# Layer 1's norms and projection in one block, by halves of the tokens, its weights fetched during layer 0's experts

## The diff under test

The first norm's function goes, and with it two of the three blocks. A new `project1` takes each tile through both norms, transposes it, and projects the tokens in two halves of 512: q and k (now split products as well), four tiles of values, two linears, and then the same for the second half. ScalarE takes part in the second norm (`xhat`). Gamma and beta arrive as columns. The weights live in a new object, loaded behind expert block 7 and split by ScalarE in steps 12 to 15 of the experts' loop and by GpSimd after its last gather.

```diff
-def norm_tiles(nc, tag, sems, x, scale, shift, h, mv, eps_col, hT=None, ident=None, loads=None, next_stats=None):
...
 def experts0(...):
             def _(sp):
                 for b in range(load.RING, NSB):
                     load(sp, b, b % load.RING)
+                    if b == load.RING + 3:
+                        pw.load(sp)
...
             @block.scalar
...
+                    if 12 <= b < 16:
+                        k, cols = pw.part(b - 12)
+                        act.wait_ge(pw.w_loaded, 16)
+                        act.activation(pw.hi[:, k, cols], pw.w[:, k, cols], ACT.Copy).then_inc(pw.hi_done, 1)
...
             @block.gpsimd
...
+                for n in range(4):
+                    k, cols = pw.part(n)
+                    pool.wait_ge(pw.hi_done, n + 1)
+                    pool.tensor_tensor(pw.lo[:, k, cols], pw.w[:, k, cols], pw.hi[:, k, cols], ALU.subtract).then_inc(pw.lo_done, 1)
...
+class ProjectWeights1:
+        cols = 6 * QK1 + 2 * EXP1
+        self.w = sb("expand", [P, KD, cols])
+        self.hi, self.lo = sb("expand_hi", [P, KD, cols], F32R), sb("expand_lo", [P, KD, cols], F32R)
+        self.pm, self.bias, self.ln_cols = sb("pm", [P, 1]), sb("bias", [P, T]), sb("ln_cols", [P, 2, KD])
...
+    def load(self, sp):
+        sp.dma_start(self.w[:], self.src["expand_t"]).then_inc(self.w_loaded, 16)
+        sp.dma_start(self.pm[:], self.src["pos_mult"].to_broadcast([P, 1])).then_inc(self.rest_loaded, 16)
+        sp.dma_start(self.ln_cols[:], self.src["ln_cols"]).then_inc(self.rest_loaded, 16)
+        sp.dma_start(self.bias[:], self.src["rel"]).then_inc(self.rest_loaded, 16)
+
+    def part(self, n):
+        k, half = n // 2, n % 2
+        cols = self.w.shape[2] // 2
+        return k, slice(half * cols, (half + 1) * cols)
...
+def project1(nc, norm_sems, x_res, scale, shift, stats, mv, eps_col, ident, pw, hm, qT, kT, value, catT, mask_b):
...
+            @block.vector
...
+                def shifted(t):
+                    if t >= 6:
+                        dve.wait_ge(hm_done, t - 5)
+                    dve.scalar_tensor_tensor(z[t % 6][:], x_res[:, t, :], mv[:, t, 0:1], scale, ALU.subtract, ALU.mult).then_inc(z_done, 1)
+
+                def normed(t):
+                    dve.wait_ge(z_done, t + 1)
+                    dve.scalar_tensor_tensor(hm[:, t, :], z[t % 6][:], rstd2[:, t:t + 1], shift, ALU.mult, ALU.add).then_inc(hm_done, 1)
+                    dve.wait_ge(hm_done, t + 1)
+                    tile_stats(dve, norm_sems, norm3, hm[:, t, :], stats, mv2, t)
...
+                def low(c):
+                    dve.wait_ge(h_hi_done, c + 1)
+                    dve.tensor_tensor(h_lo[:, :, half(c)], hT[:, :, half(c)], h_hi[:, :, half(c)], ALU.subtract).then_inc(h_lo_done, 1)
...
+                dve.wait_ge(pw.rest_loaded, 48)
+                for t in range(4):
+                    shifted(t)
...
+                normed(0)
+                normed(1)
+                normed(2)
+                factors(0)
+                normed(3)
+                shifted(4)
+                factors(1)
+                shifted(5)
+                fold(0)
+                fold(1)
+                normed(4)
+                fold(2)
+                fold(3)
+                normed(5)
+                low(0)
+                factors(2)
+                shifted(6)
+                normed(6)
+                shifted(7)
+                normed(7)
+                fold(4)
+                factors(3)
+                fold(5)
...
+                fold(6)
+                fold(7)
+                low(1)
+                qk_rest(0)
+                values(0)
...
+                linears(0)
+                qk_rest(1)
+                values(1)
+                linears(1)
...
+            @block.scalar
...
+                deviation(0)
+                deviation(1)
+                scaled(0)
+                scaled(1)
+                for t in range(4):
+                    fold(t)
+                high(0)
+                deviation(2)
+                scaled(2)
+                deviation(3)
+                fold(4)
+                fold(5)
+                scaled(3)
+                fold(6)
+                fold(7)
+                high(1)
+                qk_high(0)
+                act.wait_ge(pos_abs, 1)
+                act.activation(pos_e[:, 1:2], pos_e[:, 0:1], ACT.Exp).then_inc(pos_ln, 1)
+                act.wait_ge(pos_ln, 1)
+                act.activation(pos_l[:], pos_e[:, 1:2], ACT.Ln, bias=1.0).then_inc(pos_ln, 1)
+                value_gates(0)
+                linear_gates(0)
+                qk_high(1)
+                value_gates(1)
+                linear_gates(1)
...
             @block.tensor
...
+                def qk(j, c):
+                    product(qk_bank(j, c)[0:3 * QK1, :], (pw.hi, pw.lo), slice(3 * j * QK1, 3 * (j + 1) * QK1),
+                            (h_hi, h_lo), half(c)).then_inc(qk_ready, 1)
...
+                for t in range(4):
+                    turn(t)
+                pe.wait_ge(pw.lo_done, 4)
+                pe.wait_ge(h_lo_done, 1)
+                qk(0, 0)
+                qk(1, 0)
+                turn(4)
+                for t in range(HT):
+                    values(t)
+                    if t < HT - 1:
+                        turn(HT + 1 + t)
+                pe.wait_ge(qk_copied, 2)
+                linear(0, 0)
+                pe.wait_ge(v_done, 2)
+                linear(0, 1)
+                pe.wait_ge(h_lo_done, 2)
+                pe.wait_ge(v_done, 4)
+                qk(0, 1)
+                qk(1, 1)
+                for t in range(HT, NT):
+                    values(t)
+                pe.wait_ge(qk_copied, 4)
+                linear(1, 0)
+                linear(1, 1)
```

More of the change, by code:

```diff
@@ L124, in __init__ @@
             nc.alloc_semaphore("ln_" + n) for n in ("stats", "mv", "std", "rstd", "z", "h", "turned", "copied", "copied_k1", "cols"))
-        self.norms = self.turns = self.folded = self.tiled = 0
+        self.norms = self.turns = self.folded = self.tiled = self.inside = 0
 def tile_stats(dve, sems, norm, x_t, stats, mv, t):
@@ L227, in _ @@
                 for t in range(NT):
-                    pe.wait_ge(sems.h, norms * NT + t + 1)
+                    pe.wait_ge(sems.h, (norms - sems.inside) * NT + t + 1)
                     if t >= 2:
@@ L922, in __call__, with experts0 @@
         sp.dma_start(self.w_dn[i][:], self.src["w_dn0"][:, bass.ds(b * EPB, EPB)]).then_inc(self.w_ready[i], 16)
-def experts0(nc, src, load, norm_sems, stats, mv, h_rows, place, info, slot_c, own, posT, mod1, gate, x_res):
+def experts0(nc, src, load, pw, norm_sems, stats, mv, h_rows, place, info, slot_c, own, posT, mod1, gate, x_res):
     with ExitStack() as ctx:
@@ L1140, in _, with __init__, sb @@
                     pool.tensor_tensor(x, x, part[:, q], ALU.add).then_inc(added, 1)
-def project1(nc, w_loaded, pos_loaded, w, pm, hT, qT, kT, value, catT, bias, mask_b):
-    VAL, PRE = EXP1 - D, EXP1
+class ProjectWeights1:
+    def __init__(self, nc, ctx, src):
+        def sb(name, shape, dt=F32):
+            return ctx.enter_context(nc.sbuf_tensor(name, shape, dt))
+        self.src = src
+        cols = 6 * QK1 + 2 * EXP1
+        self.w = sb("expand", [P, KD, cols])
+        self.hi, self.lo = sb("expand_hi", [P, KD, cols], F32R), sb("expand_lo", [P, KD, cols], F32R)
+        self.pm, self.bias, self.ln_cols = sb("pm", [P, 1]), sb("bias", [P, T]), sb("ln_cols", [P, 2, KD])
+        self.w_loaded, self.rest_loaded, self.hi_done, self.lo_done = (
+            nc.alloc_semaphore("w1p_" + n) for n in ("w_loaded", "rest_loaded", "hi_done", "lo_done"))
+    def load(self, sp):
[8 more added lines that the diff above has]
+def project1(nc, norm_sems, x_res, scale, shift, stats, mv, eps_col, ident, pw, hm, qT, kT, value, catT, mask_b):
+    VAL, PRE = 6 * QK1 + EXP1 - D, EXP1
+    LIN = 6 * QK1
+    HT = NT // 2
     with ExitStack() as ctx:
@@ L1157, in sem @@
             return nc.alloc_semaphore("p1_" + n)
+        z = [sb(f"p1_z{i}", [P, D]) for i in range(6)]
+        xhat = [sb(f"p1_xhat{i}", [P, D]) for i in range(4)]
+        mv2, std2, rstd2 = sb("mv2", [P, NT, 2]), sb("p1_std2", [P, NT]), sb("p1_rstd2", [P, NT])
+        std3, rstd3, nmr3 = sb("p1_std3", [P, NT]), sb("p1_rstd3", [P, NT]), sb("p1_nmr3", [P, NT])
+        hT = sb("h2T", [P, KD, T])
         gate_v = [sb(f"gate_v{i}", [P, D]) for i in range(2)]
@@ L1161, in project1 @@
         pos_e, pos_l, pos_s = sb("pos_e", [P, 2]), sb("pos_l", [P, 1]), sb("pos_s", [P, 2])
+        h_hi, h_lo = sb("h2_hi", [P, KD, T], F32R), sb("h2_lo", [P, KD, T], F32R)
         ps = [ctx.enter_context(nc.psum_tensor(f"p1_ps{i}", [P, 512], F32)) for i in range(8)]
-        h_hi, h_lo = sb("h2_hi", [P, KD, T], F32R), sb("h2_lo", [P, KD, T], F32R)
-        w_hi, w_lo = sb("expand_hi", [P, KD, 2 * EXP1], F32R), sb("expand_lo", [P, KD, 2 * EXP1], F32R)
-        w_v = w[:, :, 6 * QK1:]
```

(209 more changed lines are left out.)

6 lines of the change are left out of this document (3 added, 3 removed).

## What the kernel has to compute

```python
x = x + gb * _L0_ffn_ref(h, ...)                      # 64 experts, 8 per token
...
h = _layernorm(x, axis=-1) * (1 + ca) + sa            # first norm, modulated
x = x + ga * _L1_attn_ref(h, ...)

def _L1_attn_ref(x, ln_gamma, ln_beta, expand, project, pos_mult):
    mu = x.mean(-1, keepdims=True)
    var = x.var(-1, keepdims=True)
    h = (x - mu) * jax.lax.rsqrt(var + 1e-05) * ln_gamma + ln_beta      # second norm
    fused = jnp.einsum('bsd,ed->bse', h, expand)                       # 256 -> 32 + 32 + 512 + 512
    query, key_ = fused[..., :qk_dim], fused[..., qk_dim:2 * qk_dim]
    linear = fused[..., 2 * qk_dim:2 * qk_dim + expand_dim]
    pre_gelu = fused[..., 2 * qk_dim + expand_dim:]
    geglu = linear * jax.nn.gelu(pre_gelu, approximate=False)
    geglu_local, value = geglu[..., :expand_dim - v_dim], geglu[..., expand_dim - v_dim:]
    ...
```

## The kernel as it stood

| what | number |
|---|---|
| time, median of 3 | 882.89 us |
| the profiled execution's own time | 884.58 us |
| its span | 882.6 us, mean granted TensorE clock 0.928 |
| TensorE / VectorE / ScalarE / GpSimd busy | 88% / 63% / 43% / 42% |
| layer 0's experts: expert weights, each of 16 blocks | 768 KB + 384 KB, median 5.1 and 6.3 us to landing (530 to 596 us) |
| DMA from 530 to 596 us | mean 240 GB/s, fullest slice 396 GB/s |
| layer 1's norms and projection | 611.96 to 667.61 us |

### Profiler output for the unedited kernel

How to read it: one execution, slowest core, us unless ns; L and a number is a source line. 1 busy time by engine, 2 the same in 40 slices (tenths; PEclk the granted TensorE clock), 3 DMA queues, 4 the chain that set the end, 5 groups by cost and what they waited for, 6 DMA issues and landing times. The chain is left out here.

```text
span 882.6 us, 15620 instructions
## 1 busy us (share of the span) xinstructions
PE 773.4 (88%) x5202; PEld 658.6 (75%) x5216; DVE 557.2 (63%) x1300; ACT 376.6 (43%) x805; POOL 371.5 (42%) x369
## 2 busy tenths in 40 slices
PE   4869999999999999999989838993597976999996
PEld 1448899888998989999889625663286855888885
DVE  4457777777777777776378477757545843545444
ACT  1346566665666656666633222221433232222221
POOL 0157777777777777776200022112201303534431
PEclk9779999999999999999999869997597985999998
DMA  8000000000000000000110527971101001121101
GB/s 333 18 10 10 10 10 9 9 9 9 9 9 9 9 9 9 1 1 1 34 58 25 191 85 226 263 229 47 46 1 65 1 2 36 42 62 42 48 21 48
DMA packets 23289, 45.35 MB, mean 51 GB/s; under 512 B 4304, under 2 KB 15952, under 8 KB 22608
## 3 DMA queue, kind: packets, MB, share of 16 engines
q1 hardware_dynamic: 22480, 42.71, 15.2%
q0 software_dynamic: 768, 2.10, 0.9%
HBM read 42.70 MB, written 2.10 MB: 51 GB/s over the span
## 5 line engine op out<-in xcount | busy, mean ns | idle before, releaser
L463 PE MATMUL o_ps<-wv_t,ckv 128*128 128x128 f32 x1152 | 152.1, 277 | 4.7 <-DVE outT L527 4.7
L463 PEld LDWEIGHTS o_ps<-wv_t,ckv 128*128 128x128 f32 x1152 | 138.5, 192 | 10.9 <-issue 10.5
L619 POOL TENSOR_SCALAR wide<-wide,rinv 128x128 f32<-128x128 f32 (+7 forms) x128 | 96.1, 750 | 102.6 <-DVE rinv L512 102.6
L578 ACT ACTIVATE wide<-s_ps,nmax 128x128 f32<-128x128 f32 (+7 forms) x128 | 95.0, 742 | 50.1 <-DVE nmax L519 48.6
L519 DVE CUSTOM_DVE_ANT_0 s_ps<-s_ps,mask_w 128x128 f32<-128x128 f32 (+7 forms) x128 | 96.8, 756 | 12.3 <-PE s_ps L440 9.4
L610 POOL TENSOR_TENSOR qk_lo<-ckvT,qk_hi 128x512 fp32r<-128x512 f32 x64 | 82.2, 1285 | 9.1 <-ACT qk_hi L544 9.1
L453 PE MATMUL t_ps<-ident,wide 128*128 128x128 f32 x576 | 83.8, 272 | 1.6 <-POOL wide L619 1.4
L600 POOL TENSOR_TENSOR ckvT<-tok_T 128x512 f32<-128x512 f32 x64 | 82.6, 1291 | 3.0 <-DVE tok_T L500 3.0
L565 ACT ACTIVATE wv_t<-t_ps 128x512 f32<-128x512 f32 (+3 forms) x128 | 66.0, 515 | 40.8 <-PE t_ps L453 40.1
L440 PE MATMUL s_ps<-qk_hi 128*128 128x256 f32 (+2 forms) x192 | 76.3, 397 | 3.0 <-ACT wo L591 3.0
L453 PEld LDWEIGHTS t_ps<-ident,wide 128*128 128x128 f32 x576 | 69.2, 140 | 12.2 <-POOL wide L619 2.8
(11 more groups left out here) (284 smaller groups left out, 1864.9 us busy)
## 6 DMA issues: line engine op xcount, KB each, us to landing
e_up<-in_w_up SPq DMA_DIRECT2D x16, 768.0 KB, 5.3
e_dn<-in_w_dn SPq DMA_DIRECT2D x16, 384.0 KB, 6.4
wu<-in_w_up SPq DMA_DIRECT2D x14, 320.0 KB, 3.0
wo<-in_wo_p SPq DMA_DIRECT2D x1, 2048.0 KB, 10.3
w_qk<-in_wq_split SPq DMA_DIRECT2D x16, 128.0 KB, 2.2
wd<-in_w_dn SPq DMA_DIRECT2D x14, 128.0 KB, 2.1
wmod<-in_L_wmod SPq DMA_DIRECT2D x1, 1536.0 KB, 6.3
wide<-in_wmod_p SPq DMA_DIRECT2D x1, 1536.0 KB, 6.1
```

Source lines behind the costliest of these rows:

```text
L463: mm = pe.matmul(o_ps[:, 0:P], ckv[:, kb, :], probsT[tv % 2][:, kb, :], start=(kb == 0), stop=(kb == tv))
L578: act.activation(out, view, ACT.Exp, bias=nmax[:, i % 4:i % 4 + 1], scale=-1.0, accum_out=rowsum[:, i % 4:i % 4 + 1]).then_inc(exp_done, 1)
L619: pool.tensor_scalar(p, p, rinv[:, t1 % 4:t1 % 4 + 1], 1.0, ALU.mult, ALU.mult).then_inc(norm_done, 1)
```

## Forecast, written ahead of the run

Layer 1's norms and projection (VectorE first, then TensorE) and layer 0's expert weight stream were taken to decide, pulling against each other: 882.9 - 5 + 3.7, about 881.5 us, range 875.5 to 887.

## Measured

The kernel needs nearly the same time, 0.28% more.

The changed kernel takes 887.14 us (median of 20 runs, 882.65 to 890.32) against 883.61 us (20 runs, 882.15 to 888.31): ratio 1.0028, 95% interval 1.0015 to 1.0042, so about 2.5 us slower by the ratio (1.3 to 3.7); the two medians lie 3.5 us apart. The median lies 0.14 us outside the forecast range, on the other side of the kernel before from the forecast 881.5; of the three outcomes that were given a chance, the likeliest (within 0.5%) came. The profiled executions have spans of 885.4 and 882.6 us.

What follows compares the result with a forecast made beforehand.

Steps and rivals of the forecast that it cites:

- the three outcomes that were given a chance: Whole kernel: faster by over 0.5%, chance 0.28; within 0.5%, 0.59; slower by over 0.5%, 0.13.
- The projection: Layer 1's norms and projection, 55.6 us before: would end some 4 to 6 us earlier, counted as 5.
- 34 us of products: Layer 1's projection on TensorE: 23.7 us values and linears, about 5.9 q and k, some 3 half clock, 1.5 transposes.
- a hole of about 3 us in TensorE: Layer 1's projection: the second half's fold, split and q/k copies end late, delaying the linears about 3 us.
- 1 us more for three table loads: Layer 1's projection: three table loads stand ahead of the first value gate, about 1 us.
- The splits: Weight splits on ScalarE and GpSimd: claimed to fall into idle time; no cost in the sum.
- The stall: Layer 0's experts: 1.77 MB queued ahead of block 8's weights stall TensorE once, 3 to 4.5 us, counted as 3.7.
- a slack of one to two: Layer 0's experts: block 8's weights could come one to two us later before TensorE waits.
- the slow end (269): Weight queue in layer 0's experts: 269 GB/s, the rate at which the weights already streamed; 6.6 us for the added load.
- The fast end: Weight queue in layer 0's experts: 396 GB/s, the table's fullest slice; 4.5 us for the added load.
- -5 and +3.7: The sum's two terms in us: layer 1's norms and projection shorter by 5, TensorE's wait in layer 0's experts 3.7.
- The prediction's way to end slower: Full 6.6 us wait in the experts, and idle projection time drops the clock, eating the 5 us: about 889 us.

## Looking back

### Why the prediction was wrong

**Main cause of the outcome.** The change wins 4.8 us in layer 1 and loses 8.0 us in layer 0's experts, because the projection's 1.77 MB go into the weight queue as one burst between expert blocks 7 and 8. With that load alone moved there in the kernel before, the experts took 7.95 us more (the whole change: 8.01) and the kernel 892.37 us, ratio 1.0068. With the load moved ahead of the experts' loop and all else of the change kept, the kernel took 878.49 us, ratio 0.9936.

**The projection: right in its mechanism, its 5 us partly by luck.** The prediction had q and k start 7.3 us earlier in the stage, 34 us of products, a hole of about 3 us in TensorE before the linears, 1 us more for three table loads of ScalarE ahead of the first value gate, and a stage 5 us shorter. These terms do not add up to 5: the products took 33.25 us before, so 7.3 us less 0.8 less 4 leaves about 2.5. Measured: 7.5 us earlier (13.2 us into the stage against 20.7), 32.99 us of products, a hole of 2.92 us, 4.8 us shorter. The products were 1 us shorter than counted, and the further 1 us did not appear as idle time of TensorE, though the three table loads took 1.28 us each. The products behind the hole ran at half clock until about 651.4 us, which had been counted only among the ways to lose.

**The splits: right.** It said that the splits on ScalarE and GpSimd fall into idle time. With the load out of the way and the splits left in, the experts took 62.1 us from block 4 on, against 63.5 before.

**The stall: right in its mechanism, too small by half.** The prediction saw the weights stream at a DMA share of 0.89 and TensorE wait 1.17 us for block 7's, put the burst at 4.5 to 6.6 us, took off a slack of one to two, and booked 3.7 us. This is the term that failed: the experts took 8.0 us more. It went wrong in three places:

- The delay. Block 8's down weights landed 13.5 us after their issue, before 6.6: 6.9 us more, as if the added 1.77 MB had gone at 257 GB/s, a little below even the slow end (269) of the prediction. The fast end was the fullest slice of the trace (396 GB/s), which the queue reached for a moment and did not keep: in the last 3 us of the wait the engines were full (1.02) and moved 257 GB/s. Over the whole 13.5 us they moved 312 GB/s, part of it block 9's weights (last section), so the 6.9 us are not shown to be the added bytes' transfer alone.
- The slack. Before, those weights landed at 552.59 + 6.6 = 559.2 us and TensorE came for them at 560.05: 0.9 us, not one to two. The wait became 5.50 us, and 0.82 us more for the gathered rows, which were late at the same time.
- The clock. A stall was priced as its own length. After the 5.50 us the granted clock was 0.50, and block 8's step took 7.03 us instead of 4.50, without an idle moment in it: 2.5 us that no term of the sum had. With 48 unused products put into the wait the clock stayed at 1.00 and the step took 4.49 us.

A page of the Trainium skill, "TensorE: Matmul & The Clock Gate", section "HAM oscillation — how this bites in real kernels", says that TensorE, idle long enough in a wait for a DMA, is throttled, so that the next tile starts at the lower clock. The trace agrees, with 0.50 behind the wait for weights. Behind the hole of 2.92 us in the projection, which VectorE ended and no DMA, it was 0.50 as well.

From block 7's up product to block 8's it is 6.85 us more, the half clock adds 2.53, and 1.37 us come back net in waits that are shorter or fall elsewhere: 8.0. With the two measured terms in place of -5 and +3.7 the sum, -4.8 + 8.0, gives 3.2 us slower, within what the times say (1.3 to 3.7, ratio 1.0028). The prediction's way to end slower, about 889 us, asked for a stall of the full 6.6 us and a drop of the clock in the projection that eats the whole 5 us: the stall and the drop came, and the stage kept its 4.8 us.

**Size of the burst or number of bytes.** In six pieces behind six blocks the same bytes cost 2.1 us instead of 8.0 and the kernel took 882.29 us, ratio 0.9967: no wait for weights was over 1.01 us, and the up products behind them took 0.86 us, as at full clock. So the price is not that of the bytes alone. Three of the pieces also went earlier than the burst, and whether their size or their place saved more was not tried.

### What to carry to other kernels

Before a load is put behind a running ring of weights, its landing must be set against the slack of the very next block (landing time in the trace to the moment the consumer comes for it), at a rate no better than the mean of that stretch (here 269 GB/s, and the added bytes cost as if at 257), not at its best slice; what goes beyond the slack is waiting. A stall of TensorE of some microseconds is priced with the work behind it at half clock: here 5.5 us of waiting cost another 2.5, and 5.1 us another 1.7 in the kernel before with that load alone moved. If the bytes are known early, a stretch before the loop in which the queue has room (here a DMA share of 0.22 from 510 to 520 us) takes the bytes at no cost that the runs show: 878.49 us, ratio 0.9936 to the kernel before, where the change as it stands has 1.0028. Small pieces spread over the loop come next by the profiles (2.1 us of the price left), though the intervals of the two times overlap.

### What the runs showed of the hardware that had not been expected

The next load shares the queue with the one that is waited for. Block 9's up weights were issued at 558.94 us, block 8's down weights at 553.06. The answers for these two transfers, the block 9 one first:

```profile
DMA to landing us min/median/max: 8.2/8.2/8.2
...
DMA to landing us min/median/max: 13.5/13.5/13.5
```

They landed at 567.1 and 566.6 us, within 0.6 us of each other, though one was issued 5.9 us later. The 768 KB of the block 9 transfer cannot all have moved in those 0.6 us, since the fullest 3 us of this stretch ran at 410 GB/s: in its last microseconds the late transfer did not have the engines to itself. A page of the Trainium skill, "DMA: Bandwidth & Descriptors", section "Queues, rings and completion order", says that completion is "not FIFO per issuing engine". These two still landed in the order of their issue; in the added burst `pos_mult` did not: issued at 550.60 us, it landed at 558.0, ahead of the 1,216 KB of `expand`, issued at 549.03 and landed at 558.4. How much of the 5.50 us the sharing with block 9's load made was not tried.

TensorE's clock at the start of the experts' loop differs between executions with the same instructions there: from block 0's product to block 4's it was 18.9 us at a granted clock of 0.75 in the changed kernel, and 21.8 us at 0.53 in the run that adds 48 products to it ahead of block 8. That is as large as the measured difference of 2.5 us, so profiles are compared here from a point behind it.
